# Crop heads written from PSUM by ScalarE, fp32 copies shared with VectorE, planes' sums on TensorE

### Which function is being tuned?

```python
# x: (8, 128, 128, 256) fp32
def L0(v):                       # channel attention; p is (b, c, w*h)
    s = einsum('bcn,bnd->bcd', p, swapaxes(p, 1, 2))
    m = softmax(s, axis=-1)
    n = einsum('bnc,bcd->bnd', swapaxes(p, 1, 2), m)
    return gamma * n_new + v
def L1(v, w1, b1, w2, b2):       # covariance gate over the 48 x 48 crop in the middle
    xs = v[:, oh:oh+48, ow:ow+48, :].reshape(b, c, 2304)   # a plain reshape
    cov = xs @ I_hat @ xs.T      # I_hat centres over the 2304 positions
    A = cov / trace(cov)
    # 5 Newton-Schulz steps for the square root of A, times sqrt(trace)
    y = mean(y, -1); y = relu(conv(y, w1) + b1); y = sigmoid(conv(y, w2) + b2)
    return y * v
x = x + L0(gn(x), gamma)         # gn: group norm, 32 groups
x = x + L1(gn(x), w1, b1, w2, b2)
```

### Which lines change?

ScalarE writes the fp16 head of each unit straight from PSUM. The fp32 copy is a second read of the same bank, by ScalarE in odd units and by VectorE in even ones. The head planes are copied in three thirds for each half. The sums over the planes, before a reduction on VectorE over `g32`, become 18 products with a block of ones on TensorE over the fp16 planes. In the schedule, two early products move from between the units to behind them, two stagings from the crop stage to steps n1 and n3 of the root, and the plane products of the first half are dealt out 3, 3, 2, 1 instead of 2, 2, 2, 3.

```diff
+HEADS_AT_ONCE = 3
 CHAIN = [
...
-         ("c1", "E", TP_BANKS), ("c2", "S", TP_BANKS), ("c3", "E", TP_BANKS), ("c6", "S", TP_BANKS), ("c8", "S", TP_BANKS),
-         ("c10", "S", TP_BANKS), ("crop", "EE", TP_BANKS), ("cov", "E", TP_BANKS), ("casm", "EE", COV_BANKS), ("norm", "SE", ROOT_BANKS)]
-CHAIN += [(f"n{i}", "SE", ROOT_BANKS) for i in range(6)] + [(f"v{i}", "SE", ROOT_BANKS) for i in range(4)]
+         ("c2", "S", TP_BANKS), ("c7", "S", TP_BANKS), ("crop", "EEE", TP_BANKS), ("cov", "EE", TP_BANKS), ("casm", "EE", COV_BANKS),
+         ("norm", "SE", ROOT_BANKS)]
+CHAIN += [(f"n{i}", "SSE" if i in (1, 3) else "SE", ROOT_BANKS) for i in range(6)] + [(f"v{i}", "SE", ROOT_BANKS) for i in range(4)]
@@ ScalarE
             for i, unit in enumerate(UNITS):
                 act.wait_ge(crop_ps, i + 1)
                 for m, w0, n, at in halves_of(unit):
-                    ps = crop_banks[i % CB][:, at:at + n * CROP].rearrange("p (w h s) -> p s w h", w=n, s=ROWS)
-                    last = nc.scalar.activation(unit_of(g32[m], w0, n), ps, ACT.Identity, bias=nb1[:, m:m + 1], scale=r1col[:, m:m + 1])
-                last.then_inc(g32_done, 1)
-                act.wait_ge(g32_done, i + 1)
-                for m, w0, n, _ in halves_of(unit):
-                    last = copy(unit_of(ghl[:, m, 0], w0, n), unit_of(g32[m], w0, n))
+                    last = nc.scalar.activation(unit_of(ghl[:, m, 0], w0, n), unit_ps(i, n, at), ACT.Identity, bias=nb1[:, m:m + 1],
+                                                scale=r1col[:, m:m + 1])
                 last.then_inc(gh_done, 1)
+                if i % 2:
+                    for m, w0, n, at in halves_of(unit):
+                        last = nc.scalar.activation(unit_of(g32[m], w0, n), unit_ps(i, n, at), ACT.Identity, bias=nb1[:, m:m + 1],
+                                                    scale=r1col[:, m:m + 1])
+                    last.then_inc(g32_act, 1)
...
             fill("crop")
+            act.wait_ge(e["gsums"], 1)
+            copy(gsum[:, :], ROW[:, :]).then_inc(e["gsum"], 1)
             act.wait_ge(e["srow_ps"], 1)
@@ VectorE
+            dve.wait_ge(e["nb1"], 1)
             for i, unit in enumerate(UNITS):
-                dve.wait_ge(gh_done, i + 1)
+                if i % 2:
+                    dve.wait_ge(g32_act, i // 2 + 1)
+                else:
+                    dve.wait_ge(gh_done, i + 1)
+                    for m, w0, n, at in halves_of(unit):
+                        last = ts(unit_of(g32[m], w0, n), unit_ps(i, n, at), r1col[:, m:m + 1], nb1[:, m:m + 1], ALU.mult, ALU.add)
+                    last.then_inc(g32_dve, 1)
+                    dve.wait_ge(g32_dve, i // 2 + 1)
                 for m, w0, n, _ in halves_of(unit):
                     last = tt(unit_of(ghl[:, m, 1], w0, n), unit_of(g32[m], w0, n), unit_of(ghl[:, m, 0], w0, n), ALU.subtract)
...
-                    cp(heads.rearrange("p j (b h) -> p j b h", h=CROP // ROWS), planes[:, m, :, 0:16, :]).then_inc(heads_done, 1)
-                    v.reduce_sum(gsum[:, m * C:(m + 1) * C].rearrange("p (b h) -> p b h", h=CROP // ROWS),
-                                 g32[m].rearrange("p (b j h) -> p b h j", j=PLANES, h=CROP // ROWS), AX.X).then_inc(gs_done, 1)
+                    for j in range(0, PLANES, HEADS_AT_ONCE):
+                        cp(heads[:, j:j + HEADS_AT_ONCE].rearrange("p j (b h) -> p j b h", h=CROP // ROWS),
+                           planes[:, m, j:j + HEADS_AT_ONCE, 0:16, :]).then_inc(heads_done, 1)
@@ TensorE
             def crop_unit(i):
                 if i >= CB:
-                    pe.wait_ge(g32_done, i - CB + 1)
+                    if (i - CB) % 2:
+                        pe.wait_ge(g32_act, (i - CB) // 2 + 1)
+                    else:
+                        pe.wait_ge(g32_dve, (i - CB) // 2 + 1)
...
+            def crop_sums(k):
+                for j in range(PLANES):
+                    n = k * PLANES + j
+                    at = QUADRANT * (n % 4)
+                    last = mm(ROW[at:at + QUADRANT, :], ones16[:, :], planes[:, k, j], start=(n < 4), stop=(n + 4 >= KB * PLANES))
+                return last
...
-            fill("c1")
-            crop_unit(2)
-            crop_unit(3)
-            fill("c3")
-            for i in range(4, 8):
+            for i in range(2, 8):
                 crop_unit(i)
             pe.wait_ge(lT_done, len(T_PAIRS))
             pe.wait_ge(gl_done, FIRST_HALF)
-            pe.wait_ge(heads_done, 1)
-            crop_gram(0, (0, 1))
+            pe.wait_ge(heads_done, PLANES // HEADS_AT_ONCE)
+            crop_gram(0, (0, 1, 2))
             crop_unit(8)
-            crop_gram(0, (2, 3))
+            crop_gram(0, (3, 4, 5))
             crop_unit(9)
-            crop_gram(0, (4, 5))
+            crop_gram(0, (6, 7))
             crop_unit(10)
-            crop_gram(0, (6, 7, 8)).then_inc(e["gram0"], 1)
+            crop_gram(0, (8,)).then_inc(e["gram0"], 1)
+            crop_sums(0)
             fill("crop")
             pe.wait_ge(gl_done, len(UNITS))
-            pe.wait_ge(heads_done, KB)
-            crop_gram(1, range(0, 6))
-
-            pe.wait_ge(gs_done, KB)
+            crop_sums(1).then_inc(e["gsums"], 1)
+            for i in range(2):
+                pe.wait_ge(heads_done, PLANES // HEADS_AT_ONCE + i + 1)
+                crop_gram(1, range(HEADS_AT_ONCE * i, HEADS_AT_ONCE * (i + 1)))
+
+            pe.wait_ge(e["gsum"], 1)
             for a in range(2):
-                last = mm(ROW[:, 0:C], onesf[:, :], gsum[:, a * C:(a + 1) * C], start=(a == 0), stop=(a == 1))
+                last = mm(ROW[:, 0:C], share[:, :], gsum[:, a * C:(a + 1) * C], start=(a == 0), stop=(a == 1))
             last.then_inc(e["srow_ps"], 1)
-            last = crop_gram(1, range(6, PLANES))
+            pe.wait_ge(heads_done, KB * PLANES // HEADS_AT_ONCE)
+            last = crop_gram(1, range(2 * HEADS_AT_ONCE, PLANES))
             last.then_inc(e["cov"], 1)
```

More of the change, by code:

```diff
@@ L239, in build @@
         heads_done = sem("heads_done")
-        crop_ps, gh_done, g32_done, gl_done, gs_done = (sem(n) for n in ("crop_ps", "gh_done", "g32_done", "gl_done", "gs_done"))
+        crop_ps, gh_done, g32_act, g32_dve, gl_done = (sem(n) for n in ("crop_ps", "gh_done", "g32_act", "g32_dve", "gl_done"))
         link_sem = sem("dve_link")
@@ L253, in build @@
         e = {n: sem("e_" + n) for n in (
-            "fold_d psum_done psum_read sums gram e0 e1 u0 u1 dgm diag ve r0 dgr0 r0row S Sc stat expo den W wsph wsp SW rows Q "
+            "fold_d psum_done psum_read sums gram e0 e1 u0 u1 gsums gsum dgm diag ve r0 dgr0 r0row S Sc stat expo den W wsph wsp SW rows Q "
             "qrow ve1 r1 nb1 srow_ps gram0 cov srow c0e c1e cu0 cu1 td tr_ps itr trm sq covS cent A T0 y h1ps hb z zb ez dga alpha q wfh "
@@ L303, in halves_of, with unit_ps @@
             return [(m, w0, n, 0)] if m is not None else [(m, w0, n, m * n * CROP) for m in range(KB)]
+        def unit_ps(i, n, at):
+            return crop_banks[i % CB][:, at:at + n * CROP].rearrange("p (w h s) -> p s w h", w=n, s=ROWS)
         def group_x(g):
```

### What does the profiler show before the change?

How to read it: one execution, slowest core, us unless ns; L and a number is a source line. 1 busy time by engine, 2 the same in 40 slices (tenths; PEclk the granted TensorE clock), 3 DMA queues, 4 the chain that set the end, 5 groups by cost and what they waited for, 6 DMA issues and landing times.

```text
span 219.8 us, 3690 instructions; the slowest of 8 cores (215.1 to 219.8 us)
## 1 busy us (share of the span) xinstructions
PE 195.5 (89%) x1484; PEld 141.2 (64%) x1484; DVE 165.7 (75%) x271; ACT 96.9 (44%) x136; POOL 40.2 (18%) x48
## 2 busy tenths in 40 slices
PE   2688999899999879978878999999999999999950
PEld 2334443344436767744637888899988888888840
DVE  4479978999975986669998556576689999965530
ACT  3456537647702881998704867776640000000000
POOL 3000000000000121000000000000059999990000
PEclk9999999999999999999999999999999999999996
DMA  7999699999999941250725199999989999999991
GB/s 175 268 344 327 218 325 334 321 340 325 208 189 195 197 82 28 53 97 3 135 56 95 38 176 170 194 155 212 182 169 322 362 339 333 354 341 350 350 325 43
DMA packets 63057, 47.96 MB, mean 218 GB/s; under 512 B 55872, under 2 KB 56384, under 8 KB 61376
## 3 DMA queue, kind: packets, MB, share of 16 engines
q1 hardware_dynamic: 61168, 40.90, 73.7%
q10 hardware_dynamic: 1872, 6.82, 9.0%
HBM read 17.30 MB, written 16.78 MB: 155 GB/s over the span
## 4 chain that ended last, share of the span: by engine, by line
PE 45%; DVE 13%; ACT 5%; issue 1%; POOL 0%; DVEq 0%
PE TP L844 13%; PE G L844 8%; PE ROW L844 7%; PE X L844 4%; DVE kept L680 4%; PE G L861 3%; PE MAT L844 3%; PE COL L869 2%; PE X L861 2%; ACT work L444 2%; ACT parts L391 2%; DVE parts L673 1%; DVE rest L679 1%; DVE kept L516 1%; PE ROW L875 1%
## 5 line engine op out<-in xcount | busy, mean ns | idle before, releaser
L922 PE MATMUL G<-parts 128*128 128x512 f16 x96 | 36.5, 381 | 2.3 <-DVE parts L568 2.3
L568 DVE TENSOR_TENSOR parts<-xs,parts 128x1024 f16<-128x1024 f32 x24 | 28.6, 1221 | 9.0 <-ACT parts L391 9.0
L391 ACT ACTIVATE parts<-xs 128x1024 f16<-128x1024 f32 x24 | 24.2, 1050 | 20.3 <-DMA xs<-in_x 20.3
L923 PE MATMUL G<-parts 128*128 128x384 f16 x96 | 31.3, 326 | 0.0
L391 ACT ACTIVATE kept<-xs 128x1024 f16<-128x1024 f32 x26 | 26.7, 1047 | 5.0 <-DMA xs<-in_x 5.0
L516 DVE TENSOR_TENSOR kept<-xs,kept 128x1024 f16<-128x1024 f32 x18 | 22.0, 1225 | 8.6 <-ACT kept L391 8.5
L385 POOL TENSOR_TENSOR xs<-xs,rest 128x512 f32<-128x512 f32 x14 | 17.8, 1274 | 30.5 <-DVE wf L791 30.5
L844 PE MATMUL TP<-wsp,xs 128*128 128x256 f16 x180 | 21.9, 272 | 0.0
L922 PEld LDWEIGHTS G<-parts 128*128 128x128 f16 x96 | 9.4, 98 | 18.0 <-DVE parts L568 5.1
L844 PEld LDWEIGHTS TP<-wsp,xs 128*128 128x128 f16 x180 | 17.6, 100 | 2.9
L844 PE MATMUL G<-wf,xs 128*128 128x256 f16 x156 | 18.2, 273 | 0.0
(11 more groups left out here) (231 smaller groups left out, 331.8 us busy)
## 6 DMA issues: line engine op xcount, KB each, us to landing
xs<-in_x SPq DMA_DIRECT2D x13, 1024.0 KB, 21.3
out<-xs SPq DMA_DIRECT2D x18, 512.0 KB, 7.9
out<-xs ACTq DMA_DIRECT2D x13, 512.0 KB, 8.5
xs<-in_x SPq DMA_DIRECT2D x6, 512.0 KB, 8.9
out<-xs SPq DMA_DIRECT2D x2, 256.0 KB, 5.2
xs<-kept SPq DMA_TRANSPOSE x26, 4.6
kept<-in_L_conv_w SPq DMA_DIRECT2D x16, 16.0 KB, 1.7
kept<-in_L_conv_w SPq DMA_DIRECT2D x1, 256.0 KB, 2.6
```

The costliest lines, as they stand in the source:

```text
L391: copy = lambda o, i: nc.scalar.activation(o, i, ACT.Copy)
L568: tt(half_of(gr)[:, :, C:2 * C], x_g, half_of(gr)[:, :, 0:C], ALU.subtract).then_inc(l_done, 1)
L922: mm(G0[:, :], h[:, 0:P], h, **io)
L923: last = mm(G1[:, 0:3 * P], h[:, P:C], h[:, P:2 * C], **io)
```

### What were the times without the change?

| | |
|---|---|
| median of 3 runs | 220.32 us |
| the profiled execution | 221.95 us |
| its span, slowest core (core 0) | 219.8 us |
| spans of the 8 cores | 215.1 to 219.8 us |
| mean granted TensorE clock | 0.988 to 0.999 |
| TensorE busy | 195.5 us (89%) |
| VectorE busy | 165.7 us (75%) |
| ScalarE busy | 96.9 us (44%) |
| GpSimd busy | 40.2 us (18%) |

### Did it help?

The kernel now needs 1.2% more time.

The kernel became slower: the ratio to the kernel before is 1.0124, 95% interval 1.0075 to 1.0173, which is 2.7 us (1.7 to 3.8 us) of 220.33 us. The profiled execution took 222.91 us, with a span of 220.9 us on its slowest core, core 4. (The median of all ten runs, 227.19 us, also holds disturbed runs of 226.88 us and more, which the ratio leaves out.)

The account below looks back on a forecast made before the run. No single engine was taken to bound the crop stage; TensorE sets the pace behind it. Idle time saved and products added came out even, the step-by-step walk gave 0.7 us, so 219.6 us, range 217.8 to 221.0.

Parts of the forecast that it names:

- The step that failed: Root: the two stagings moved there should cost nothing, as VectorE is busy for only 28 of its 43 us.
- The forecast way to a slower time: Root: two doubled stagings each delay the next product's copy about 1 us; 222.3 us; slower by over 1% 0.08.
- A second step: Crop stage: eighteen 256-column products for the sums add 2.0 us of TensorE, by 12 products in 1.33 us.
- The walk through the crop stage: Crop stage, step by step: covariance 1.1 us and trace product 0.7 us earlier, about 3.0 us of idle time left.
- The prediction's plain sum: Crop stage: TensorE idle time falls from 5.0 to about 3.0 us, against 2.0 us of sums added; even.
- A fp32 copy on VectorE: Crop stage: six such copies are added, about 0.6 us each, estimated from an addition out of PSUM at 0.69 us.
- one for one: Behind 118.7 us TensorE has no idle time until 162 us, so time won ahead reaches the end in full.

### Why was the prediction wrong?

**Main cause.** The change made the kernel 2.7 us slower (ratio 1.0124), where 0.7 us less was forecast. The cause is a queue of DMA transpositions in the root. The root is the serial part behind the crop stage: the Newton-Schulz steps n0 to n5 and the vector products v0 to v3, whose result is the mean `y`. The two stagings that the change moves from the crop stage into n1 and n3 (each a copy on ScalarE, a subtraction on VectorE and a DMA transposition) take two DMA transpositions with them. The DMA engines then have next to nothing to do from 108 to 123 us, and in the root the transpositions come faster than the engines finish them. ScalarE's staging must wait until one of the four staging buffers has been read, ScalarE and VectorE work in order, and behind the held staging stand VectorE's steps to the vectors that TensorE waits for. On the cores at full clock that made the root 1.9 to 2.9 us longer (32.43 to 33.43 us from the trace product to `y`, 30.57 to 30.59 us before), and the crop stage in front of it 0.67 us shorter (29.39 us against 30.03 to 30.07 us). With the stagings alone put back the kernel took 219.46 us, ratio 0.9935; with only the stagings moved in the kernel before, the ratio was 1.0163; with two transpositions left out and every staging kept, 0.9945 and no wait of TensorE in the root. The time is that of the slowest core. In the profiled execution that core, and one other of the eight, also had TensorE's clock at its lower level in the crop stage, which cost them 1.68 us more. At full clock the whole change costs 1.2 to 2.2 us, the queue's 1.9 to 2.9 us less the 0.67 us won in the crop stage; what makes up the rest of the 2.7 us is open, see below.

The load is seen in the stretches of the two kernels: before, then after, core 0 of each. On that core the crop stage ends at 118.35 us before the change and at 116.36 us after it (columns: stretch, then its length and busy us of PE, PEld, DVE, ACT, POOL, granted clock, DMA share, GB/s).

```profile
108.00:123.00 15.00, 12.22 (x89) 8.95 (x88) 12.20 (x28) 5.73 (x13) 0.55 (x1) 1.00 0.44 82
123.00:133.00 10.00, 10.00 (x66) 8.61 (x65) 6.59 (x8) 6.58 (x11) 0.38 (x2) 1.00 0.75 141
133.00:143.00 10.00, 10.00 (x77) 8.73 (x75) 5.57 (x9) 7.46 (x12) 0.00 (x0) 1.00 0.94 175
```

```profile
108.00:123.00 15.00, 15.00 (x117) 11.43 (x115) 7.18 (x25) 7.92 (x16) 0.60 (x2) 1.00 0.00 1
123.00:133.00 10.00, 10.00 (x68) 8.64 (x67) 6.95 (x10) 7.71 (x14) 1.23 (x2) 1.00 0.99 185
133.00:143.00 10.00, 10.00 (x79) 8.73 (x78) 6.13 (x8) 7.05 (x12) 0.00 (x0) 1.00 1.15 189
143.00:153.00 10.00, 8.26 (x75) 7.37 (x75) 6.21 (x15) 6.03 (x8) 0.00 (x0) 1.00 1.13 211
```

What was idle time of the DMA engines in the crop stage is a queue 25 us later. The pace of that queue is read from ScalarE's part of the stagings, after the change, core 0, once each waits for its buffer:

```profile
140.96 1.06 ACT L396 ACTIVATE kept<-xs 128x1024 f16<-128x1024 f32 x1 [1.47 <-DMA xs<-kept]
...
142.87 1.06 ACT L396 ACTIVATE kept<-xs 128x1024 f16<-128x1024 f32 x1 [0.36 <-DMA xs<-kept]
...
145.97 1.06 ACT L396 ACTIVATE kept<-xs 128x1024 f16<-128x1024 f32 x1 [1.56 <-DMA xs<-kept]
...
148.43 1.06 ACT L396 ACTIVATE kept<-xs 128x1024 f16<-128x1024 f32 x1 [0.91 <-DMA xs<-kept]
...
151.06 1.06 ACT L396 ACTIVATE kept<-xs 128x1024 f16<-128x1024 f32 x1 [1.09 <-DMA xs<-kept]
```

Four intervals in 10.1 us are 2.5 us each. The schedule asks in the steps v0 to v3 for a staging every 2.1 us (a vector product of 0.79 us and an early product of 1.33 us), before the change too; before it, ScalarE waited for no transposition there, so that stretch was entered with buffers to spare. The Trainium skill's page "Advanced Engine Details and Errata", section "X-Bar Transpose (TRN2)", expects 350 to 400 GB/s per core of DMA transpositions, and its page "DMA: Bandwidth & Descriptors", section "Latency and other measured facts", gives 261 GB/s, measured on one kernel, with a non-contiguous middle dimension. The trace does not agree with either figure, and the measurement decides: 185 to 211 GB/s with the DMA engines' share at 0.99 and above, from 123 to 153 us.

**What failed.** The step that failed put the cost of the two stagings moved into the root at nothing ("should cost nothing there"), since VectorE is busy for only 28 of its 43 us. That was true of VectorE and beside the point: a staging is three pieces of work, and its third, the DMA transposition, was not in the sum. In its place the runs showed 1.9 to 2.9 us. The DMA engines' share before the change was already 0.94 and 1.07 from 133 to 153 us, and a column of the profile showed it. The forecast way to a slower time (two stagings in one step delay a copy that the next root product waits for, 222.3 us) came near the time by luck, as it named the wrong thing: the products behind n1 and n3 waited for nothing, TensorE's idle time stood in the steps v1 and v3 (0.65 and 1.16 us on the slowest core), and with the two further passes kept and two transpositions gone it was 0.00 us.

A second step was wrong and did no harm, by luck. The prediction took the 18 new products for the sums over the planes to have 256 columns each, and put them at 2.0 us by the price of such products (12 in 1.33 us). The trace shows 512 columns each (128x512 in the line of L1001), for which the same price gives 4.0 us. They took 1.5 us of TensorE, nine of them in 0.75 us: 0.083 us each, where a product of 512 columns with a result on all 128 partitions takes 0.22 us. These write to 32 partitions each, to the four groups of 32 in turn; no run took that apart from the rest. Half the width and too high a price made up for each other.

**What held.** The walk through the crop stage: the covariance 1.1 us and the trace product 0.7 us earlier, with about 3.0 us of TensorE's idle time left. Measured: VectorE's first step behind the covariance's row 1.07 us earlier, the trace product 0.67 us earlier, idle time 2.89 us, in waits of 1.08, 0.53 and 1.28 us where 1.1, 0.5 and 1.4 us were forecast. The prediction's plain sum, idle time saved against products added, came out even; with the sums at their measured 1.5 us it gives 0.6 us (4.97 - 2.89 - 1.5), close to what was measured. A fp32 copy on VectorE took 0.65 us from its start to what follows it, where 0.6 us was estimated. From `y` to VectorE's last addition nothing changed, 63.6 us, so that time won or lost ahead of it does reach the end one for one, as forecast. With no room for a wait on the DMA engines, the range ended at 221.0 us.

**What stays open.** How much the clock adds to the queue's own waits was not settled. With the two stagings moved in the kernel before, and nothing else changed, the ratio of 1.0163 stands for 3.6 us, while the three cores that kept the full clock were only about 1.05 us slower up to VectorE's last addition. Two other cores of the same execution waited 1.4 and 2.0 us in the root, and behind these waits their clock stood at its lower level (granted clock 0.50 from 147 to 150 us on the first); their roots took 33.93 and 34.45 us, where the three took 32.0 to 32.5 us. So a wait that the queue brings can be followed by a stretch at the lower clock, which costs more again. After the change, in the profiled execution, every core kept the full clock in the root, one of them behind a wait of 1.6 us, so how often it happens is not known. That something comes on top of the waits is also seen when the stagings alone are put back: the ratio goes from 1.0124 to 0.9935, some 4 us, where the waits had made the root 1.9 to 2.9 us longer.

With the stagings alone put back, crop stage and root together are 0.8 us shorter than before, 0.35%, while the ratio says 0.65% (0.31 to 0.99%): the two agree, but the other part, if there is one, was not traced. The stores behind VectorE's last addition took 3.3 to 7.3 us by core before the change and 3.5 to 5.5 us in that kernel. Nor was it settled what decides on which core the clock falls. In the crop stage the stretch at 1.2 GHz, the lower of the two levels, follows TensorE's wait before the first plane product (after the change, core 4: 1.28 us idle, then granted clock 0.76 on average from 97 to 104 us), yet six cores with the same waits kept 2.4 GHz. The Trainium skill's page "TensorE: Matmul & The Clock Gate", section "What's actually happening", says of the products that a kernel starts with at the lower clock that their number is "run-variable", the same kernel giving different counts. The trace bears on it only in that cores with the same program and the same waits differ, two of eight against six; no run here shows how the start of the kernel varies. What the stretch costs was measured: 1.68 us in the crop stage after the change (31.07 against 29.39 us), 1.7 us with the stagings moved alone, 0.65 us before the change (30.71 against 30.06 us), where TensorE's waits of the stage shrank by 0.86 us on that core.

### What carries over to other kernels?

Follow a moved piece of work to its last engine: a staging that ends in a DMA costs DMA time in the place where it lands, and a buffer ring in front of a full queue turns that into waits of engines that looked half idle. Read the DMA share of each stretch before moving a transfer out of an idle one into it; here two transpositions taken out of a stage that had room for them cost 1.9 to 2.9 us in the next. A change that joins a rearrangement of work with a new schedule is best timed in its parts: the new work in the crop stage alone, with the schedule of before, was 0.6% faster than the kernel before and brought the trace product 1.5 us earlier, and the move of the stagings alone was 1.6% slower. And read a product's width off the row before pricing it: 512 columns were taken for 256.

### What did the runs show of the hardware that was not expected?

- A DMA transposition of 512 KB (128 partitions of 4 rows in two fp16 parts) took 2.5 us in a full queue, 185 to 211 GB/s. From issue to landing in the root it took 4.7 to 5.0 us (medians of the cores after the change) against 4.5 to 4.6 us before it, so that a full queue is seen in the distance of the buffers' releases and hardly in that figure.
- Nine products of 512 columns whose results go in turn to the four groups of 32 partitions of one PSUM bank took 0.75 us, 0.083 us each, against 0.22 us for a product of 512 columns with a result on 128 partitions. This is 2.6 times as many products in the same time.
